# Setup of a selective-scan block on 128 rows for both head groups, and a later start of the keys in a tail stage

**Trace summary.** The page is one execution under the profiler, slowest core; times in us unless marked ns, Lnnn a source line. Parts: engine busy times, 40 slices in busy tenths (PEclk is TensorE's granted clock), DMA queues, the critical chain, the costliest instruction groups (busy, mean ns, idle before and its releaser), DMA issues. The chain is left out here.

```text
span 1591.6 us, 23404 instructions
## 1 busy us (share of the span) xinstructions
PE 1407.6 (88%) x7333; PEld 919.0 (58%) x7336; DVE 1110.0 (70%) x1687; ACT 951.2 (60%) x1976; POOL 801.8 (50%) x630
## 2 busy tenths in 40 slices
PE   4699999999999954685999998599998999999984
PEld 1478787777777832332555563255455855556653
DVE  4666666676666737277999946879898666564645
ACT  4777777767777711155998924599794334543431
POOL 4377887878787724600898930079796100000001
PEclk8799999999999965797999999889999999999995
DMA  4111101111111010101000000120001200000001
GB/s 173 34 34 33 40 33 33 34 33 34 33 33 33 20 70 0 66 1 59 1 1 1 1 1 0 35 88 1 1 1 34 74 1 0 1 1 1 1 1 32
DMA packets 19418, 42.59 MB, mean 27 GB/s; under 512 B 4492, under 2 KB 7764, under 8 KB 18580
## 3 DMA queue, kind: packets, MB, share of 16 engines
q1 hardware_dynamic: 19348, 41.70, 7.8%
HBM read 40.65 MB, written 1.05 MB: 26 GB/s over the span
## 5 line engine op out<-in xcount | busy, mean ns | idle before, releaser
L919 POOL TENSOR_TENSOR m2h_G<-m2h_G,m_cb 128x768 f32<-128x768 f32 x128 | 233.5, 1825 | 79.3 <-ACT m2h_G L955 79.2
L1111 DVE SCALAR_TENSOR_TENSOR m2h_conv<-m2h_ps_x,m_vec,m2h_conv 128x506 f32<-128x506 f32 (+2 forms) x192 | 143.0, 745 | 114.9 <-ACT m2h_conv L965 106.6
L955 ACT ACTIVATE m2h_G<-m2h_ps_diff,m_minus_cum_tok 128x256 f32<-128x256 f32 (+1 forms) x512 | 173.3, 422 | 30.2 <-PE m2h_ps_diff L1031 29.7
L1570 POOL TENSOR_TENSOR bmr_state<-bmr_state,bmr_c_row 128x512 f32<-128x512 f32 x128 | 159.6, 1277 | 28.3 <-DVE bmr_state L1631 28.3
L1570 POOL TENSOR_TENSOR fmr_state<-fmr_state,fmr_c_row 128x512 f32<-128x512 f32 x128 | 159.4, 1275 | 25.4 <-DVE fmr_state L1631 25.3
L117 POOL TENSOR_SCALAR ran_ln_var_eps<-ran_ln_mean_var 128x2 f32<-128x2 f32 x4 | 1.0, 253 | 284.8 <-DVE ran_ln_mean_var L110 284.7
L1690 PE MATMUL bmr_ps_y<-bmr_state,ident 128*128 128x512 f32 x256 | 127.4, 598 | 0.2
L1690 PE MATMUL fmr_ps_y<-fmr_state,ident 128*128 128x512 f32 x256 | 126.5, 594 | 0.2
L998 PE MATMUL m2h_ps_out<-m_wo,m2h_hidden 128*128 (+1 forms) x512 | 120.7, 379 | 0.0
L1631 DVE TENSOR_TENSOR_SCAN bmr_state<-bmr_decay,bmr_ps_inp 128x512 f32<-128x512 f32 x96 | 110.3, 1200 | 13.1 <-PE bmr_ps_inp L1678 8.7
L1631 DVE TENSOR_TENSOR_SCAN fmr_state<-fmr_decay,fmr_ps_inp 128x512 f32<-128x512 f32 x96 | 110.2, 1199 | 11.6 <-PE fmr_ps_inp L1678 8.3
(11 more groups left out here) (397 smaller groups left out, 3567.4 us busy)
## 6 DMA issues: line engine op xcount, KB each, us to landing
m2h_w<-in_m_w SPq DMA_DIRECT2D x64, 256.0 KB, 2.6
raw_w<-in_ra_w SPq DMA_DIRECT2D x8, 768.0 KB, 5.1
m_wo<-in_m_wo SPq DMA_DIRECT2D x1, 4096.0 KB, 14.1
af_factors<-in_L_ffn_factors SPq DMA_DIRECT2D x1, 2048.0 KB, 9.3
raw_w_r<-in_ra_w_r SPq DMA_DIRECT2D x8, 176.0 KB, 3.3
x_feat<-in_x_feat SPq DMA_DIRECT2D x1, 1024.0 KB, 4.9
x_tok<-in_x_tok SPq DMA_DIRECT2D x1, 1024.0 KB, 6.9
bm_w_xz<-in_fm_w_xz SPq DMA_DIRECT2D x1, 1024.0 KB, 5.4
```

Of the source, the lines that this page charges most:

```text
L919: pool.tensor_tensor(G[:, q, b, :, :], G[:, q, b, :, :], chip.m2_cb[:, 2 * half + b, :].unsqueeze(1).to_broadcast([P, 2, M2_BLOCKS]), ALU. ...
L955: e = act.activation(G[:, q, b, h, lo:hi], ps_diff[:, n % 2, lo:hi], ACT.Exp, bias=chip.m2_minus_cum_tok[:, 4 * half + 2 * b + j, h, bass. ...
L1111: m = dve.scalar_tensor_tensor(out=out, in0=ps_x[:, :].rearrange("p (b t) -> p b t", b=2)[:, :, 0:SEQ - back], scalar=chip.m2_vec[:, bass. ...
L1570: pool.tensor_tensor(state[:, j, :], state[:, j, :], c_row[:, S % 2, :], ALU.mult).then_inc(read_ready, 1)
```

**Timings so far.**

- median of 3 runs: 1590.49 us (1588.23 to 1594.61)
- profiled execution: 1593.99 us, span 1591.6 us
- busy, PE / DVE / ACT / POOL: 1407.6 / 1110.0 / 951.2 / 801.8 us
- setup, ACT: softplus passes of 96x2048 (L718, L720, L722): 1.90, 1.91, 1.91 us, with a 1.28 us table load
- setup, ACT: scaling of the output weights (L727): 39.16 to 52.03 us
- first matmul of the head loop's block (L990): 57.59 us

**Reference program.**

```python
# Mamba-2 block (64 heads of 64, state 128)
proj = hidden_states @ in_proj_w                 # gate, x|B|C, dt
hbc = silu(causal_conv4(hbc) + conv_b)           # B and C: 128 features each
dt = softplus(dt + dt_bias)                      # 64 heads
dA = dt * -exp(A_log)
cum = cumsum(dA)                                 # along the sequence
scores = (C @ B.T) * exp(cum_i - cum_j) * dt_j   # causal
y = scores @ x + D * x
out = rmsnorm(y * silu(gate)) * norm_w @ out_proj_w
# end of the two-way Mamba
r = layernorm(fwd + flip(bwd) + h)
x = layernorm(x + r @ w_out.T + b_out)
```

**Modification.** In the setup the columns of `w_dt` are laid out as group 0 twice, then group 1 twice (4 x 32 = 128 columns). One matmul chain then gives both groups on 128 partitions, and each pass over dt, its logarithm, the sums and their parts has 1024 elements instead of 2048. Since a group's parts have to lie on partitions 0-31, 32-63 and 64-95, three of the six pieces are moved by transfers (`parts_moved`). ScalarE makes the softplus before it evacuates B and C, and takes the scaling of the output weights in three pieces between the two halves of Tanh; VectorE makes the sums before the convolution. `x_tok` is loaded after the other loads. In the tail GpSimd adds the output bias, VectorE makes the keys after the first two sums, and TensorE turns the keys after the last `way_out`.

```diff
-        w_dt = sb("w_dt", [P, KD, 2, 3 * 32])
+        w_dt = sb("w_dt", [P, KD, P])
...
-        z = sb("z", [3 * 32, 2, TOK])
+        z = sb("z", [P, TOK])
...
             def _(sp):
...
                 sp.dma_start(chip.m2_wo[:, :, :], dram["m2_wo"]).then_inc(wo_loaded, 16)
+                sp.dma_start(chip.x_tok[:, :, :], dram["x_tok"]).then_inc(chip.x_tok_loaded, 16)
+                parts = chip.m2_cum_parts
+                sp.wait_ge(parts_ready, 1)
+                sp.dma_start(parts[0:32, 1, :], high[64:96, :]).then_inc(parts_moved, 16)
+                sp.dma_start(parts[32:64, 1, :], mid[96:128, :]).then_inc(parts_moved, 16)
+                sp.wait_ge(parts_ready, 2)
+                sp.dma_start(parts[64:96, 0, :], low[0:32, :]).then_inc(parts_moved, 16)
+                sp.wait_ge(parts_moved, 48)
+                sp.wait_ge(chip.x_tok_loaded, 16)
...
             def _(pe):
-                pe.wait_ge(chip.x_loaded, 32)
+                pe.wait_ge(chip.x_loaded, 16)
                 pe.wait_ge(loaded, 64)
-                for group in range(2):
-                    for half in range(2):
-                        for k in range(KD):
-                            m = pe.matmul(ps_dt[0:96, group, half, :], w_dt[:, k, group, :],
+                for half in range(2):
+                    for k in range(KD):
+                        m = pe.matmul(ps_dt[:, 0, half, :], w_dt[:, k, :],
...
                 pe.wait_ge(dt_ready, 1)
                 turn(0, soft)
+                pe.wait_ge(cum_ready, BATCH)
+                turn(1, cum)
                 pe.wait_ge(bc_ready, 2)
...
                 m.then_inc(cb_made, 1)
-                pe.wait_ge(cum_ready, BATCH * 2)
-                turn(1, cum)
...
             def _(act):
...
+                act.activation(z[:, :], ps_dt[:, 0, :, :].rearrange("p a t -> p (a t)"),
+                               ACT.Identity, bias=dt_bias[:, 0:1]).then_inc(z_ready, 1)
+                act.wait_ge(z_ready, 1)
+                act.activation(soft[:, :], z[:, :], ACT.Abs).then_inc(abs_ready, 1)
...
+                act.activation(soft[:, :], soft[:, :], ACT.Ln, bias=1.0).then_inc(ln_ready, 1)
                 act.wait_ge(vec_ready, 2)
                 for which in range(2):
...
+                    act.wait_ge(bc_made, which + 1)
                     act.activation(conv[:, which, :, :].rearrange("p b t -> p (b t)"),
...
-                act.wait_ge(conv_ready, 2)
-                act.activation(tanh[:, :, :], conv[:, :, :, :].rearrange("p w b t -> p w (b t)"), ACT.Tanh).then_inc(tanh_ready, 1)
                 act.wait_ge(wo_loaded, 16)
...
+                scale_out(range(0, 12))
+                for which in range(2):
+                    act.wait_ge(conv_ready, which + 1)
+                    act.activation(tanh[:, which, :], conv[:, which, :, :].rearrange("p b t -> p (b t)"),
+                                   ACT.Tanh).then_inc(tanh_ready, 1)
+                    scale_out(range(12 + 10 * which, 22 + 10 * which))
...
             def _(dve):
...
+                dve.wait_ge(ln_ready, 1)
+                dve.scalar_tensor_tensor(out=soft[:, :], in0=z[:, :], scalar=0.0, in1=soft[:, :],
+                                         op0=ALU.max, op1=ALU.add).then_inc(dt_ready, 1)
...
+                for b in range(BATCH):
+                    span = slice(b * SEQ, (b + 1) * SEQ)
+                    dve.tensor_tensor_scan(cum[:, span], run_ones[:, :], z[:, span], 0.0,
+                                           ALU.mult, ALU.add).then_inc(cum_ready, 1)
                 dve.wait_ge(vec_ready, 2)
                 for which in range(2):
                     dve.wait_ge(evacuated, which + 1)
...
+                then_wait(dve.tensor_copy(high[:, :], cum[:, :]))
+                then_wait(dve.tensor_tensor(rest[:, :], cum[:, :], high[:, :], ALU.subtract))
+                dve.tensor_copy(mid[:, :], rest[:, :]).then_inc(parts_ready, 1)
                 for which in range(2):
+                    dve.wait_ge(tanh_ready, which + 1)
                     dve.scalar_tensor_tensor(out=tanh[:, which, :], in0=tanh[:, which, :], scalar=1.0,
...
+                dve.tensor_tensor(low[:, :], rest[:, :], mid[:, :], ALU.subtract).then_inc(parts_ready, 1)
+                dve.wait_ge(parts_ready, 2)
+                dve.tensor_copy(parts[0:32, 0, :], high[0:32, :])
+                dve.tensor_copy(parts[32:64, 0, :], mid[32:64, :])
+                dve.tensor_copy(parts[64:96, 1, :], low[64:96, :])
...
@@ bi_end
             def _(pool):
+                pool.wait_ge(tables, 48)
+                for b in range(BATCH):
+                    x = chip.x_tok[:, 2 * b:2 * b + 2, :]
+                    pool.tensor_tensor(x, x, b_out[:, :].unsqueeze(1).to_broadcast([P, 2, D]), ALU.add).then_inc(biased, 1)
...
                 way_out(2)
-                turn_kv()
                 turn_total(0)
                 way_out(3)
+                turn_kv()
...
                 act.wait_ge(tables, 48)
+                keep_feat(0)
                 act.wait_ge(kv_turned, 1)
                 act.activation(kv_feat[:, :], ps_M[:, :, :].rearrange("p a t -> p (a t)"), ACT.Copy).then_inc(kv_kept, 1)
-                keep_feat(0)
...
-                prepare_kv()
-                dve.wait_ge(tables, 48)
-                for b in range(BATCH):
-                    x = chip.x_tok[:, 2 * b:2 * b + 2, :]
-                    then_wait(dve.tensor_tensor(x, x, b_out[:, :].unsqueeze(1).to_broadcast([P, 2, D]), ALU.add))
                 sum_way(0)
                 sum_way(1)
                 scale(0, 0, total, normed)
+                prepare_kv()
                 sum_way(2)
...
@@ load_and_constants
             sp.dma_start(chip.x_feat[:, :, :], dram["x_feat"]).then_inc(chip.x_loaded, 16)
-            sp.dma_start(chip.x_tok[:, :, :], dram["x_tok"]).then_inc(chip.x_loaded, 16)
```

More of the change, by code:

```diff
@@ L598, in mamba2_setup @@
         sb, ps, sem = part.sb, part.ps, part.sem
-        w_dt = sb("w_dt", [P, KD, 2, 3 * 32])
+        w_dt = sb("w_dt", [P, KD, P])
         w_bc = sb("w_bc", [P, KD, 2, P])
-        dt_bias = sb("dt_bias", [3 * 32, 2])
-        a = sb("a", [3 * 32, 2])
-        z = sb("z", [3 * 32, 2, TOK])
[L604 to L607, removed]
+        dt_bias = sb("dt_bias", [P, 1])
+        a = sb("a", [P, 1])
+        z = sb("z", [P, TOK])
+        soft = sb("soft", [P, TOK])
+        cum = sb("cum", [P, TOK])
+        rest = sb("rest", [P, TOK])
+        high, mid, low = sb("high", [P, TOK], BF16), sb("mid", [P, TOK], BF16), sb("low", [P, TOK], BF16)
+        run_ones = sb("run_ones", [P, SEQ])
         mask_f = sb("mask_f", [P, P])
@@ L614, in mamba2_setup @@
         loaded, vec_loaded, dt_made, bc_made = sem("loaded"), sem("vec_loaded"), sem("dt_made"), sem("bc_made")
-        wo_loaded, wo_scaled = sem("wo_loaded"), sem("wo_scaled")
+        wo_loaded, wo_scaled, parts_ready, parts_moved = sem("wo_loaded"), sem("wo_scaled"), sem("parts_ready"), sem("parts_moved")
         vec_ready, tables = sem("vec_ready"), sem("tables")
@@ L627, in _ @@
             def _(sp):
-                sp.dma_start(w_dt[:, :, :, :], dram["m2_w_dt"]).then_inc(loaded, 16)
+                sp.dma_start(w_dt[:, :, :], dram["m2_w_dt"]).then_inc(loaded, 16)
                 sp.dma_start(w_bc[:, :, :, :], dram["m2_w_bc"]).then_inc(loaded, 16)
@@ L662, in _ @@
             def _(pe):
-                pe.wait_ge(chip.x_loaded, 32)
+                pe.wait_ge(chip.x_loaded, 16)
                 pe.wait_ge(loaded, 64)
-                for group in range(2):
-                    for half in range(2):
-                        for k in range(KD):
-                            m = pe.matmul(ps_dt[0:96, group, half, :], w_dt[:, k, group, :],
-                                          chip.x_feat[:, k, half * 512:(half + 1) * 512], start=(k == 0), stop=(k == KD - 1))
+                for half in range(2):
+                    for k in range(KD):
+                        m = pe.matmul(ps_dt[:, 0, half, :], w_dt[:, k, :],
+                                      chip.x_feat[:, k, half * 512:(half + 1) * 512], start=(k == 0), stop=(k == KD - 1))
                 m.then_inc(dt_made, 1)
@@ L676, in _ @@
                     m.then_inc(bc_made, 1)
-                pe.wait_ge(z_ready, 2)
+                pe.wait_ge(z_ready, 1)
                 def turn(n, source):
                     for t in range(TILES):
[L681 to L684, removed]
+                        m = pe.transpose(ps_dt[:, n, t // 4, (t % 4) * P:(t % 4 + 1) * P], source[:, t * P:(t + 1) * P],
+                                         chip.ident[:, :])
                     m.then_inc(tok_made, 1)
@@ L702, in _ @@
                 act.activation(a[:, :], a[:, :], ACT.Exp).then_inc(a_ready, 1)
-                act.wait_ge(chip.x_loaded, 32)
+                act.wait_ge(chip.x_loaded, 16)
                 act.activation(chip.m2_x_parts[0][:, :, :], chip.x_feat[:, :, :], ACT.Copy).then_inc(x_high_ready, 1)
```

(66 more changed lines are left out.)

**Outcome.** Change in run time: -0.5%.

| | before | after |
|---|---|---|
| median | 1591.07 us (4 runs, 1588.23 to 1594.61) | 1583.7 us (4 runs, 1581.09 to 1584.66) |
| profiled execution, span | 1593.99 us, 1591.6 us | 1584.66 us, 1582.0 us |
| first matmul of the head loop's block | 57.59 us | 45.72 us |
| first matmul of the tail stage | 1219.84 us | 1207.38 us |
| first fold matmul of the tail stage | 1240.64 us | 1230.93 us |

The ratio is 0.995 (95% interval 0.9926 to 0.9974): faster, but by 7.4 us and not by 16.5, and outside the range. The profiled executions differ by 9.3 us and the spans by 9.6. By the traces, 11.87 us were won in the setup and 0.59 between it and the tail; in the tail, from its first matmul to its first fold, 20.80 us became 23.55, so 2.75 were given back; from the fold to the end the two kernels agree within 0.11 us (350.96 and 351.07).

The account below looks back on a forecast made before the run. Setup and tail were taken as serial stretches whose savings come off the total nearly in full, VectorE making the setup's last step. 1590.5 less 13 (setup) and 3.5 (tail) gave 1574 us, range 1567 to 1582.

Parts of the forecast that it names:

- have slack: Tail: GpSimd's additions of the output bias take some 5 us and have slack.
- the first sum: Tail: VectorE starts it when the product arrives, near 1223.5 us, not behind four bias additions of 2.86 us.
- the stretch from the tail's first matmul to its first fold: Tail: the first fold comes at 1237 us against 1240.64, 3.5 us less.
- the third product: Tail, TensorE: the third and fourth products follow nearly without a gap.
- the forecast length: Tail: length up to the first fold, which was forecast at 1237 us.
- a last step at about 42.5 us: Setup: ScalarE's 1.5 us copy of the causal products ends it at about 42.5 us, about 13 us earlier.
- The start: Setup: the wait for loads, until 10.2 us before, ends at 7 to 8 us with x_tok no longer ahead.
- Ln's end: Setup: Bias, Abs, Exp, a table load and Ln take 5.5 us after dt near 13.5 us, ending at 19 us.
- the transfers between partitions: Setup: the transfers, estimated at 2.5 us each, end before the copy of the causal products does.
- VectorE's dt and four scans: Setup: VectorE needs about 4.3 us for dt and four of the eight scans.
- the causal products: Setup, TensorE: they take 4.74 us and end at about 41 us.
- The risk named as strongest: Head loop: 1.2 instead of 2.4 GHz for 45 us longer loses 22 us, giving 1596 us; chance of slower 0.02.

**Why the gain was smaller than predicted.**

**The main cause.** The prediction put the bias additions on GpSimd at "some 5 us" and said that they "have slack". They had none. In the program the additions stand ahead of the rstd of the first sum, and their data landed only 7.87 us after the stage's first matmul. GpSimd took the two in that order: the rstd's first step began at 1220.27 us, when the additions were done. Statistics ready at 1213.0 us therefore got their rstd at 1221.3; TensorE sat idle for 4.15 us, came back at 1.2 GHz (granted clock 0.50 from 1223 to 1227 us), and needed 5.81 us for a product that takes 3.62 where the clock does not fall. So the stretch from the tail's first matmul to its first fold, forecast to shrink by 3.5 us, grew from 20.80 to 23.55 us. With the same additions moved behind the rstds, and nothing else, it took 16.57 us, and the kernel 1577.1 us where it had taken 1583.7. That leaves 3 us to the forecast of 1574, of which the setup is 1.1; the rest is within what executions of one kernel differ by.

**What was right in the tail.** The arithmetic of the rest held where the additions did not stand in the way: the first sum was forecast 3.7 us after the stage's start and came at 3.73; the third product followed the second without a gap (48 matmuls in 10.60 us); and the forecast length, 1237 less 1219.84 or 17.2 us, is near what the kernel with the additions moved reached (16.57). The failing step is one clause, that the additions "have slack": a check made on the durations of an engine and not on its order and on the landing of its operand. The trace before showed GpSimd idle until the statistics came:

```profile
1231.44 0.23 POOL L1901 TENSOR_SCALAR bme_var_eps<-bme_mean_var 128x2 f32<-128x2 f32 x1 [13.83 <-DVE bme_mean_var L2070]
```

These 13.83 us are no slack for additions whose bias lands late and that stand ahead of an instruction on the path.

**The order of the keys.** That the stretch grew takes two things at once: a rstd that comes late, and keys that are made and turned only after it. With the additions left in front and the keys put back first, the stretch took 19.47 us against 23.55, and the kernel 1577.5 us: the keys' work then filled the wait. The prediction gave the keys no term. It named only the bias additions as what the first sum had waited behind; in the trace before, the keys stood there too, from 1223.12 us to the additions' start at 1226.56. What the keys' later place is worth beside an early rstd was not measured.

**A side effect of the setup on the tail.** With the new setup and the old tail the stretch took 22.97 us and not 20.80; with the old setup and the new tail 21.11 and not 23.55. So beside the new setup either tail is 2.2 to 2.4 us longer, over 1100 us later; in both, the load that it waits for lands 1.5 us later, and the product behind the longer gap is slower. In every kernel with the new setup one of the tail's loads is issued in 1.4 to 1.8 us; in the two with the old setup all take 0.33 to 0.55 us. The forecast had no term for it. Why the issue is slow is not settled (below).

**The setup.** The forecast followed the setup's new order engine by engine, to a last step at about 42.5 us and an end 13 us earlier; measured were 44.70 us, and 11.87 us at the head loop's first matmul. The start (7.32 us; forecast 7 to 8) and Ln's end (19.2; forecast 19) held, and the transfers between partitions stayed off the path as forecast. Two terms were too small. VectorE's dt and four scans, put at 4.3 us, ended 6.1 us after Ln. The softplus' last pass took 2.79 us of them, where another pass of its kind and size took 1.18 (half of 2.35): it began while GpSimd was at its two selects, 13.12 to 20.91 us. In the five traces with this setup the pass began between 19.2 and 19.9 us and always ended at 22.0, so its end followed the selects and not its start. The Trainium skill ("SBUF — State Buffer", section "SBUF: two separate sides") says that VectorE and GpSimd share one pair of ports and that a VectorE instruction with two SBUF inputs and a GpSimd one that reads SBUF exclude each other: whichever starts first holds the pair for its whole length. The trace agrees: this pass reads two SBUF tiles and the selects read one, and the pass ends 1.09 us after the selects, close to the 1.18 us that it needs alone. No run moved the selects. And the causal products took 5.45 us, not 4.74: TensorE had been idle for 11.06 us before them, and the granted clock over them was 0.52 (0.60 before). The gap alone does not set their length: in the kernel with the keys put back, whose setup is the same, they took 4.40 us after 11.36 us of idle time, at 0.65.

**The sum.** By the profiled executions: 11.87 us won in the setup (13 forecast), 2.75 lost in the tail (a gain of 3.5 forecast), 0.5 elsewhere, or 9.6 us in the span. The medians differ by 7.4 us; the 2 us between are within what executions of one kernel differ by (1588.23 to 1594.61 before). The risk named as strongest, a lower clock in the head loop, did not occur: its stretch from 57.6 to 560 us had a granted clock of 0.99 before and 1.00 after.

**What to carry to other kernels.**

When work moves to an idle engine, look at what stands behind it in that engine's order and at when its operand lands: 4.93 us of additions that nobody waited for yet held a 0.72 us rstd that everyone waited for, and cost 7 us of the tail. Put such filler behind the small instructions on the path, and ask of every gap it opens whether another engine has work to fill it, since a gap on TensorE can be paid twice, as idle time and at half the clock afterwards (the gaps of 1.86 us and more here were, one of 1.67 us was not). Read the length of the changed stretch from the trace beside the total: it showed where the time went, within the 2 us that the medians leave open.

**What the runs showed of the hardware that was not expected.**

- A gap of 4.15 us on TensorE was followed by matmuls at a granted clock of 0.50 (5.81 us for 16), a gap of 2.65 us by 4.92 us for the same 16, and a gap of 1.67 us by 3.62 us. But a gap of 1.86 us, with the keys put back, was followed by 5.41 us for 16, at a clock of 0.68: the length of a gap alone does not give its price. The Trainium skill ("TensorE: Matmul & The Clock Gate", Part 1) describes a clock of 1.2 or 2.4 GHz by the engine's activity; the trace agrees with the two levels (1.00 from 1207.4 to 1218.0 us, 0.50 from 1223 to 1227).
- One load of the tail's nine was issued in 1.78 us and not 0.43, and the transfers around it landed later (sine table 4.0 us after its issue and not 2.5). In the kernel after a transfer of instructions falls between 1207.4 and 1208.6 us, just ahead of it. In the kernel before it came between 1210 and 1215 us, before that stage began at 1219.84. The profile's queue of that kind in these two windows (packets, MB, share of 16 engines), of the kernel after:

```profile
q8 instruction: 1, 0.02, 9.3%
```

and of the kernel before:

```profile
q8 instruction: 1, 0.02, 1.5%
```

In all five kernels with the new setup, such a transfer on that queue falls in the first 1 us after the tail's first matmul; in the two with the old setup it came 5 to 6 us before that matmul. That the new setup's additional issues and waits move the point at which instructions are fetched into the tail's loads would fit this; no run tested it, and it stays open.
